# Q and K projected feature-major in windows of 512 tokens, one head at a time

## The edit

Q and K are computed with features on the partitions. There are 2 windows of Q and 16 of K and V, each of 512 tokens. For every head of a window (`fm_unit`), 16 matmuls give 128 features x 512 tokens; the pair swap of the rotation is a matmul with an fp32 permutation matrix; sums over the features are fp32 matmuls with a column of ones; mean and variance are rows on one partition, and are spread over the partitions by two more fp32 matmuls with a row of ones. The cosine and sine tables are made once for a window (`window_tables`). The layer norm of the next window's four tiles stands behind every fourth head. K and V weights are both resident, K over the place of Q. The FFN weights' transposes are cut into 17 slices, the first ahead of Q, with one buffer in the place of two. The sum of squares of the input's layer norm comes from ScalarE's accumulator. K is stored as [D, T], and attention loads a head in one DMA. Cut to its core:

```diff
+    def fm_unit(h, wt, akvw, wb, dstap, bcol, first_w=()):
+        ...
+        for ki in range(DCH):
+            ...
+            tvp = emit("te", "matmul", bank(par, wt),
+                       wb[:, ki * D + h * HD:ki * D + (h + 1) * HD],
+                       akvw[:, ki * KWT:ki * KWT + wt],
+                       start=(ki == 0), stop=(ki == DCH - 1),
+                       inc=(s_te if ki == DCH - 1 else None))
+        av = emit("act", "activation", zw, bank(par, wt), AFT.Identity,
+                  bias=BCOLS[:, bcol:bcol + 1], scale=1.0,
+                  waits=[(s_te, tvp), (s_dve, gate)], inc=s_act)
+        bg[par] = (s_act, av)
+        tvs = emit("te", "matmul", bank(2, wt), PSWAPT, zw, start=True,
+                   stop=True, waits=[(s_act, av)] + bgw(2), inc=s_te)
+        emit("dve", "tensor_tensor", sqw, bank(2, wt), RIT[:, 0:wt], OP.mult,
+             waits=[(s_te, tvs)])
+        drain("dve")
+        emit("dve", "tensor_tensor", zw, zw, RRT[:, 0:wt], OP.mult)
+        drain("dve")
+        emit("dve", "tensor_tensor", zw, zw, sqw, OP.add)
+        drain("dve")
+        dvm = emit("dve", "nop", inc=s_dve)
+        bg[2] = (s_dve, dvm)
+        avq = emit("act", "activation", sqw, zw, AFT.Square,
+                   waits=[(s_dve, dvm)], inc=s_act)
+        tv1 = emit("te", "matmul", bank(3, wt)[0:1, :], ONESCF, zw,
+                   start=True, stop=True, waits=[(s_dve, dvm)] + bgw(3),
+                   inc=s_te)
+        tv2 = emit("te", "matmul", bank(7, wt)[0:1, :], ONESCF, sqw,
+                   start=True, stop=True, waits=[(s_act, avq)] + bgw(7),
+                   inc=s_te)
+        emit("dve", "tensor_scalar", R0, bank(3, wt)[0:1, :], 1.0 / HD, None,
+             OP.mult, waits=[(s_te, tv1)])
+        drain("dve")
+        emit("dve", "scalar_tensor_tensor", R3, R0, -1.0, R0, OP.mult, OP.mult)
+        drain("dve")
+        emit("dve", "scalar_tensor_tensor", R1, bank(7, wt)[0:1, :], 1.0 / HD,
+             R3, OP.mult, OP.add, waits=[(s_te, tv2)])
+        drain("dve")
+        emit("dve", "tensor_scalar", R1, R1, EPS, None, OP.add)
+        ...
+        rsqrt_ref(r2, R1, R3)
+        emit("dve", "scalar_tensor_tensor", r5, bank(3, wt)[0:1, :],
+             -1.0 / HD, r2, OP.mult, OP.mult)
+        drain("dve")
+        dv3 = emit("dve", "nop", inc=s_dve)
+        bg[3] = (s_dve, dv3)
+        tvb1 = emit("te", "matmul", bank(6, wt), o2, r2,
+                    start=True, stop=True, waits=[(s_dve, dv3)] + bgw(6),
+                    inc=s_te)
+        tvb2 = emit("te", "matmul", bank(3, wt), o5, r5,
+                    start=True, stop=True, waits=bgw(3), inc=s_te)
+        emit("dve", "tensor_tensor", zw, zw, bank(6, wt), OP.mult,
+             waits=[(s_te, tvb1)])
+        drain("dve")
+        emit("dve", "tensor_tensor", zw, zw, bank(3, wt), OP.add,
+             waits=[(s_te, tvb2)])
+        ...
+        emit("dve", "tensor_scalar", znw, zw, HGB[:, 0:1], HGB[:, 1:2],
+             OP.mult, OP.add)
+        drain("dve")
+        dv5 = emit("dve", "nop", inc=s_dve)
+        sv = dma("sp", stw, dstap, znw, waits=[(s_dve, dv5), (stw, stw.n)])
+        unit_end[par] = emit("dve", "nop", waits=[(stw, sv)], inc=s_dve)
+    ...
+    for wi, (kind, w) in enumerate(WINS):
+        ...
+        for h in range(H):
+            fw = [(s_dve, akv_done)]
+            ...
+                fm_unit(h, wt, AKV[w % 2], WKB,
+                        st_kn[h * P:(h + 1) * P, w * KWT:(w + 1) * KWT],
+                        DCH + h, first_w=fw)
+            if ok_il and h % 4 == 3 and nxt:
+                pre_tile_chain(**nxt.pop(0))
+        if kind == "kv":
+            for ti in range(KTPW):
+                ...
+                v_unit(gt, AKV[w % 2], first_w=fv, evac_w=ev)
+            ptr_slice(w + 1, NKW + 1)
-    for g in range(NGRP):
-        for t in range(NTG):
-            ...
-            pre_tile_chain(x_d[gt * P:(gt + 1) * P, :],
-            ...
-        tables_done = group_tables(NTG)
-        ...
-        wk = load_wkv_half(0, kguard)
-        emit("te", "nop", waits=[(swkv, wk), (s_dve, tables_done)])
-        for t in range(NTG):
-            tvp = proj_tiles(t, WKVH, 0, D, D)
-            k_sweep_tile(g, t, tvp)
-        wk = load_wkv_half(1, [(s_te, s_te.n)])
-        emit("te", "nop", waits=[(swkv, wk)])
-        for t in range(NTG):
-            tvp = proj_tiles(t, WKVH, 0, D, 2 * D)
-            v_sweep_tile(g, t, tvp)
-        ptr_slice(g + 1, n_ptr)
```

More of the change, by code:

```diff
@@ L195, in build @@
     ctx = ExitStack()
-    AR_U = 49600
+    AR_U = 50736
     arena_t = ctx.enter_context(nc.sbuf_tensor("arena", [P, AR_U], F32))
     A = Arena(arena_t[:], AR_U)
-    small_t = ctx.enter_context(nc.sbuf_tensor("small", [P, 1280], F32))
+    small_t = ctx.enter_context(nc.sbuf_tensor("small", [P, 368], F32))
     SM = small_t[:]
@@ L213, in build @@
     ONESBR = onesbr_t[:]
+    frow_t = ctx.enter_context(nc.sbuf_tensor("frowS", [1, P], F32))
+    FROWT = frow_t[:]
+    identf_t = ctx.enter_context(nc.sbuf_tensor("identfS", [P, P], F32))
+    IDENTF = identf_t[:]
+    pswap_t = ctx.enter_context(nc.sbuf_tensor("pswapS", [P, P], F32))
+    PSWAPT = pswap_t[:]
+    onesr_t = ctx.enter_context(nc.sbuf_tensor("onesrS", [P, P], F32))
+    ONESRB = onesr_t[:]
     def bank(b, w=512, o=0):
@@ L281, in build @@
     LROW = sm(QT)
-    ANG2 = sm(2 * HD)
-    WRK2X = sm(2 * HD)
+    BCOLS = sm(3 * DCH)
+    HGB = sm(2)
+    SGNC = sm(1)
+    ONESCF = sm(1)
+    NMS = sm(8)
     BBF = BBFr.bitcast(BF16)
@@ L290, in build @@
     dma("sp", sx, ONESBR, onesbr_d[:, :])
-    dma("sp", sx, FDUP, fdup_d[:, :])
-    dma("sp", sx, TCOLS, tcols_d[:, :])
-    dma("sp", sx, TCO, tco_d[:, :])
-    emit("dve", "memset", NEGPI, -PI)
+    dma("sp", sx, FROWT, frow_d[:, :])
+    dma("sp", sx, IDENTF, identf_d[:, :])
+    dma("sp", sx, PSWAPT, pswap_d[:, :])
+    dma("sp", sx, SGNC, sgnc_d[:, :])
+    dma("sp", sx, ONESCF, onescf_d[:, :])
+    dma("sp", sx, HGB[:, 0:1], hgc_d[:, :])
+    hl_v = dma("sp", sx, HGB[:, 1:2], hbc_d[:, :])
+    emit("dve", "memset", NEGPI, -PI)
+    drain("dve")
+    emit("dve", "memset", ONESRB, 1.0)
+    drain("dve")
+    emit("dve", "tensor_scalar", HGB, HGB, SCL, None, OP.mult,
+         waits=[(sx, hl_v)])
     drain("dve")
@@ L345, in build @@
     BCOLB = A.f("gcolp")[:, 2 * DCH:2 * DCH + 2].bitcast(BF16)
-    gl1 = dma("sp", sx, GCOL[:, 0:DCH], gqc_d[:, :])
-    gl2 = dma("sp", sx, GCOL[:, DCH:2 * DCH], gkc_d[:, :])
+    gl1 = dma("sp", sx, GCOL[:, 0:DCH], gqc_d[:, :],
+              waits=[(sx, sx.n)])
+    gl2 = dma("sp", sx, GCOL[:, DCH:2 * DCH], gkc_d[:, :],
+              waits=[(sx, sx.n)])
     A.alloc("bcolf", DCH * 2)
     BCOLF = A.f("bcolf", 2 * DCH)
-    bl1 = dma("sp", sx, BCOLF[:, 0:DCH], bqc_d[:, :])
-    bl2 = dma("sp", sx, BCOLF[:, DCH:2 * DCH], bkc_d[:, :])
+    bl1 = dma("sp", sx, BCOLF[:, 0:DCH], bqc_d[:, :],
+              waits=[(sx, sx.n)])
+    bl2 = dma("sp", sx, BCOLF[:, DCH:2 * DCH], bkc_d[:, :],
+              waits=[(sx, sx.n)])
     emit("dve", "nop", waits=[(sx, sx.n)])
@@ L364, in build @@
             buf = WPREP[:, (ki % 2) * 2 * D:(ki % 2) * 2 * D + cols]
-            w = [(s_dve, bc_done)] if ki == 0 and nm == "q" else []
+            w = [(s_dve, negb_done)] if ki == 0 and nm == "q" else []
             w.append((sptw, sptw.n))
@@ L401, in build @@
     r1 = dma("sp", sx, ROWT[0:1, 0:D], V["bq"][0:1, :],
-             waits=[(s_dve, prep_done["kv"])])
-    r2 = dma("sp", sx, ROWT[0:1, D:2 * D], V["bkv"][0:1, 0:D])
+             waits=[(s_dve, prep_done["kv"]), (sx, sx.n)])
+    r2 = dma("sp", sx, ROWT[0:1, D:2 * D], V["bkv"][0:1, 0:D],
+             waits=[(sx, sx.n)])
     emit("dve", "nop", waits=[(sx, r2)])
@@ L414, in build @@
     r3 = dma("sp", sx, ROWT[0:1, 0:D], V["bkv"][0:1, D:2 * D],
-             waits=[(s_dve, bvd)])
+             waits=[(s_dve, bvd), (sx, sx.n)])
     emit("dve", "nop", waits=[(sx, r3)])
@@ L422, in build @@
     A.release("vrow", "wprep", "gcolp", "bcolf", "brow")
+    nbc = 3 * DCH
+    mk = prep_all
+    for c0 in range(0, nbc, 4):
+        cn = min(4, nbc - c0)
+        for j in range(cn):
+            c = c0 + j
+            w0 = []
+            if j == 0:
+                w0 = bgw(7) + [(s_dve, prep_all)]
+            tvb = emit("te", "matmul", bank(7, 1, o=j),
+                       BROWS[0:1, c * P:(c + 1) * P], ONESBR[0:1, 0:1],
+                       start=True, stop=True, waits=w0,
+                       inc=(s_te if j == cn - 1 else None))
+        emit("dve", "tensor_copy", BCOLS[:, c0:c0 + cn], bank(7, cn),
+             waits=[(s_te, tvb)])
+        drain("dve")
+        mk = emit("dve", "nop", inc=s_dve)
+        bg[7] = (s_dve, mk)
+    bcols_done = mk
+    A.alloc("brow_v", D // 2)
+    BRV = A.b("brow_v", D)
+    emit("dve", "tensor_copy", BRV[0:1, :], BROWS[0:1, 2 * D:3 * D],
+         waits=[(s_dve, bcols_done)])
+    drain("dve")
+    bcols_done = emit("dve", "nop", inc=s_dve)
```

(307 more changed lines are left out.)

224 lines of the change are left out of this document (82 added, 142 removed).

## The computation

```python
xn = layernorm(x)
q  = (layernorm(xn, gq, bq) @ Wq + bq).heads();  k, v = (layernorm(xn, gkv, bkv) @ Wkv + bkv).heads()
q, k = q * HD**-0.25, k * HD**-0.25
# rotary: pairs (yr, yi), angle = t * f, scaled by m = norm(xn) of the token
out_r = yr * m*cos(ang) - yi * m*sin(ang);  out_i = yr * m*sin(ang) + yi * m*cos(ang)
qn, kn = layernorm(q, gh, bh), layernorm(k, gh, bh)      # over the 128 features of a head
a = softmax(qn @ kn.T / sqrt(HD)) @ v
y = x + (a @ Wo + bo) + (silu(xn @ Wg.T) * (xn @ Wu.T)) @ Wd.T
```

## Where the time went without the edit

| what | value |
| --- | --- |
| time, median of 2 runs | 15424.91 us (15337.03 to 15512.79) |
| profiled execution, its own time | 15175.04 us |
| span of its slowest core | 15173.5 us |
| TensorE matmuls busy | 6689.0 us (44%) |
| VectorE busy | 3122.8 us (21%) |
| ScalarE busy | 1891.3 us (12%) |
| stretch 2294.5 to 9100 us (groups of K and V), 6805.5 us | TensorE 2220.43, VectorE 2098.29, ScalarE 499.13 us busy; granted clock 0.62 |

### Profiler output for the unedited kernel

How to read it: one execution, slowest core, us unless ns; L and a number is a source line. 1 busy time by engine, 2 the same in 40 slices (tenths; PEclk the granted TensorE clock), 3 DMA queues, 4 the chain that set the end, 5 groups by cost and what they waited for, 6 DMA issues and landing times.

```text
span 15173.5 us, 106163 instructions; the slowest of 8 cores (15027.4 to 15173.5 us)
## 1 busy us (share of the span) xinstructions
PE 6689.0 (44%) x30614; PEld 3650.3 (24%) x44064; DVE 3122.8 (21%) x5139; ACT 1891.3 (12%) x3050; POOL 164.9 (1%) x315
## 2 busy tenths in 40 slices
PE   1000312503414234033251341428887558888886
PEld 0000101201102012011120110114443226666663
DVE  1101515224043051250431413400000000000001
ACT  0000001000000000000000000000000004545541
POOL 0000000000000000000000000000000000000000
PEclk8555655756657567566575665667877987878777
DMA  3898131131221311303213122122223441011102
GB/s 96 114 110 120 27 80 35 40 83 31 69 76 35 74 45 51 93 19 75 62 38 82 34 63 81 34 80 53 59 50 104 148 148 51 23 34 33 25 23 89
DMA packets 1435332, 982.47 MB, mean 65 GB/s; under 512 B 1252262, under 2 KB 1303591, under 8 KB 1414215
## 3 DMA queue, kind: packets, MB, share of 16 engines
q1 hardware_dynamic: 1385658, 697.63, 17.6%
q0 software_dynamic: 49168, 278.02, 9.8%
HBM read 790.95 MB, written 318.77 MB: 73 GB/s over the span
## 4 chain that ended last, share of the span: by engine, by line
PE 37%; DMA 26%; DVE 14%; issue 6%; another core or an unknown queue 6%; DVEq 5%; ACT 5%; POOL 1%; SPq 0%; ACTq 0%; POOLq 0%
PE psum L1225 37%; DVE arena L1225 10%; DMA trtS<-wgu_bf 6%; DMA arena<-wdnT 6%; DVEq L1225 5%; DMA wguT<-trtS 4%; DVE small L1225 4%; ACT arena L1225 4%; DMA trtS<-wdn_bf 3%; DMA arena<-wkv_bf 2%; DMA wdnT<-trtS 2%; DMA arena<-Wkv 1%; POOL arena L1225 1%; DMA arena<-Wq 1%
## 5 line engine op out<-in xcount | busy, mean ns | idle before, releaser
L1225 PE MATMUL psum<-arena 128*128 128x512 bf16 (+2 forms) x23414 | 5584.7, 393 | 1597.7 <-DVE arena L1225 429.6
L1225 PE MATMUL psum<-identS,arena 128*128 128x128 bf16 x2432 | 331.6, 303 | 6145.2 <-DVEq L1221 6133.6
L1225 PEld LDWEIGHTS psum<-arena 128*128 128x128 bf16 (+1 forms) x23744 | 2346.6, 102 | 2507.1 <-issue 1658.6
L1225 PEld LDWEIGHTS <-arena 128*128 128x128 bf16 x13056 | 1419.6, 109 | 1752.7 <-issue 1441.7
L1225 PEld LDWEIGHTS psum<-identS,arena 128*128 128x128 bf16 x2432 | 223.2, 132 | 6273.3 <-issue 6273.3
L1225 DVE TENSOR_REDUCE small<-arena 128x16 f32<-128x2048 f32 (+2 forms) x290 | 646.0, 2267 | 3520.8 <-DMA arena<-x_full 3392.3
L1225 ACT ACTIVATE arena<-psum,small 128x512 bf16<-128x512 f32 x2048 | 1191.4, 801 | 1176.7 <-PE psum L1225 1176.7
L1225 DVE TENSOR_TENSOR arena<-arena 128x1024 f32<-128x1024 f32 (+3 forms) x587 | 858.8, 1505 | 1638.9 <-ACT arena L1225 1544.5
L1225 ACT ACTIVATE arena<-psum 128x512 f32<-128x512 f32 (+1 forms) x672 | 350.3, 600 | 5042.3 <-PE psum L1225 5042.3
L1225 ACT ACTIVATE arena<-arena 128x2048 f32<-128x2048 f32 (+1 forms) x146 | 275.6, 1887 | 4155.0 <-DMA arena<-x_full 2101.3
L1225 PE MATMUL psum<-arena,onesS 128*1 128x256 bf16 x4096 | 491.9, 285 | 0.0
(11 more groups left out here) (28 smaller groups left out, 897.7 us busy)
## 6 DMA issues: line engine op xcount, KB each, us to landing
arena<-wkv_bf POOLq DMA_DIRECT2D x256, 512.0 KB, 12.2
arena<-wdnT SPq DMA_DIRECT2D x256, 512.0 KB, 3.3
wgu_bf<-Wgu POOLq DMA_DIRECT2D x8, 8192.0 KB, 360.9
wguT<-trtS SPq DMA_DIRECT2D x256, 256.0 KB, 2.6
arena<-x_full SPq DMA_DIRECT2D x64, 1024.0 KB, 5.2
arena<-wguT SPq DMA_DIRECT2D x128, 512.0 KB, 5.8
wdn_bf<-Wdn POOLq DMA_DIRECT2D x4, 8192.0 KB, 820.1
st_kn<-arena SPq DMA_DIRECT2D x64, 512.0 KB, 3.8
```

Of the source, the lines that this page charges most:

```text
L1225: ins = getattr(eng, meth)(*args, **kw)
```

## Expected

The prediction took a serial chain in the projection stage, not a busy engine, as the bound. Its sum: 15.2 + 4.28 (units) - 0.37 (reloads) + 0.4 (tables) + 0.15 (first slice) = 19.6 ms, range 18,300 to 20,700 us.

## Measured

Run time went up by 24.8%.

The changed kernel takes 19067.4 us (median; 18720.51 to 19123.35), the kernel before 15263.12 us (15049.03 to 15512.79). The ratio is 1.2481 (95% interval 1.2302 to 1.266): slower by a quarter. Some executions of either kernel run one to two per cent longer, at a lower granted clock on one die, and the ratios are taken from the others.

The account below looks back on a forecast made before the run.

Parts of the forecast that it names:

- The main cause: Projection stage: 72 Q and K tiles, 3.50 ms, become 288 serial units of 27 us, 7.78 ms, 4.28 ms more.
- the fp32 matmuls: Within a unit: five, each twice the two 0.50 us passes for 256 columns or slightly less, 9.3 us on the path.
- the row steps with their square root: Unit statistics on one partition: seven steps 5.0 us, a reciprocal 3.5, Square root and waits 0.8 to 1.
- The window tables: Tables made for each window: predicted to add about 0.4 ms.
- The reloads of weights: K or V weights: 16 reloads of 23.4 us go, 0.37 ms less.
- The transposing DMAs: Exposed transposing DMAs: predicted to stay about equal.
- The first slice: First transposing slice: holds back the first x loads until the weight casts are done, about 0.15 ms.
- The layer-norm chain of a tile: Layer-norm chains: predicted to stay about equal.
- The strongest way to the other side: Units overlap to VectorE's 13 us, 3.74 ms; lost reloads pay; 15,600 us; chances 0.01 faster, 0.02 within 2%.

## Looking back

### Why the prediction was right, and where its terms were off

**The main cause, as forecast.** The forecast was that Q and K would go from 72 tiles (128 tokens, all 16 heads) of 48.6 us, 3.50 ms, to 288 units (one head of one window of 512 tokens) of about 27 us, which cannot overlap, because each step needs the one before and TensorE's program holds a unit's small matmuls ahead of the next projection. The trace shows 25.2 us: 288 x 25.2 = 7.26 ms, 3.76 ms more, while the whole stretch ahead of the FFN grew by 3.87 ms. This is the cause of the slowdown: a serial chain of small steps for each head and window, in which TensorE idles 9.7 us at one place alone while the statistics pass over one partition.

**That it is the chain and not the amount of work is shown by runs.** With the next head's projection put ahead of the broadcasts in TensorE's program, and all work kept, the kernel took 17853.56 and 18126.4 us in two runs, against 18720.51 at the least for the changed kernel (median 19067.4). With VectorE's wait for a unit's store also moved two units later it took 17693.85 us (ratio to before 1.1737 in place of 1.2481). With the statistics rows cut to 128 of 512 elements, and TensorE's work untouched, it took 17517.83 us (1.1483). Had TensorE's added busy time of 1.9 ms (4429 us of the stage of K and V against 2548) set the time, none of these would have gained; and in the first two VectorE's busy time in the stage stayed within 2 us of 3899, so its amount did not set the time either.

**The statistics are where the layout lost.** Before, mean and variance of a 128-token tile lay as 128x16, sixteen heads beside each other on 128 partitions, and their small steps took 3.3 us for 128 tokens and all heads (2625.53 to 2628.78 in the trace before, of which three rows):

```profile
2625.53 0.25 DVE L1225 TENSOR_SCALAR small<-small 128x16 f32<-128x16 f32 x2
...
2627.02 0.25 DVE L1225 RECIPROCAL small<-small 128x16 f32<-128x16 f32 x1 [0.49 <-ACT small L1225]
...
2628.60 0.18 DVE L1225 TENSOR_SCALAR small<-small 128x16 f32<-128x16 f32 x1
```

As rows of 1x512 on one partition they take 10.9 us for 512 tokens of one head, 43.6 us for the same 128 tokens and 16 heads (4 units). Set against each other that is 40 of the 52 us by which four units (100.8 us) exceed a tile (48.6).

**The term that was mis-sized: the fp32 matmuls.** The forecast put 9.3 us of a unit on five of them, by doubling the 0.50 us that one pass of 256 columns shows. But recorded durations of such passes overlap and are no price on the path: a pass of 512 columns shows 1.12 us, and four of them, both broadcasts, took 2.17 us together. In the unit that begins its broadcasts at 6005.97 us of the trace after, the broadcasts hold up the next projection by 2.15 us, the swap holds up VectorE by 1.20 (6015.40 to 6016.60), and the first sum by 1.13 (6019.17 to 6020.30); the second sum runs behind the first row steps but for 0.16. That is about 4.6 us on the path in place of 9.3. Against it the row steps with their square root took 10.9 us where about 9.4 had been put down: beside the reciprocal there are nine of them, and the forecast counted seven. With smaller differences elsewhere the unit came out at 25.2 in place of 27, which is 0.5 ms of the 0.53 between the forecast 19,600 us and the measured 19,067. That the sum of a unit was off by less than 2 us while one term was off by nearly 5 is in part luck: the errors had opposite signs.

**The smaller terms.** These are read from the traces; no run isolates them. The window tables cost 18.9 us each (from the load at 3475.27 to the first projection at 3494.17), 0.34 ms for 18, against 0.4. The reloads of weights, 0.37 ms in the forecast, had held TensorE for 413.5 us in the trace before, and are gone. The transposing DMAs stayed exposed, as said: 2300 us for all slices, against 2266. The first slice, now ahead of Q, takes 177 us (1434.59 to 1611.39) with the first load of x behind it, and Q's first projection starts 97 us later than before (1731.94 against 1635.10), where 0.15 ms had been put down; in return the slice of 276 us behind Q (2018.49 to 2294.51 before) is gone, which the forecast did not name. The layer-norm chain of a tile was called unchanged, and now holds TensorE for 18.9 us (3240.9 to 3259.8), where tiles followed each other at 17.4 us (reductions at 2300.39 and 2317.82), with the work on their rotation tables in these 17.4.

**The strongest way to the other side did not come.** It asked for units that overlap down to 13 us of VectorE's work. Even with the projection moved, the store wait moved and rows of 128 elements, the units took 14.4 us (median of the trace) and the kernel 16100.39 us, still above the 15263.12 before.

### What to carry to other kernels

Count the partitions of each small step before changing a layout: a statistic kept as a row on one partition costs as much as the whole tile (0.68 against 0.69 us for 512 columns), and a reciprocal five times that. Where a loop's unit is a chain over three engines, put the next unit's independent work into the in-order program ahead of the step that waits; here that alone was worth about 1 ms of 19. Price a unit by its chain, and not by the busy time of any engine, and price a step of the chain by what the next step waits for, not by its recorded duration.
